# Embedding tower: leading table parts by ScalarE's rounding write, and a changed order at both ends

### What does this kernel compute?

```python
e = jnp.stack([tbl_0[ids[:, 0]], ..., tbl_25[ids[:, 25]]], axis=1)   # 2048 x 26 x 128
T = jnp.concatenate([r_dense[:, None, :], e], axis=1)                 # 2048 x 27 x 128
Z = jnp.einsum('bnd,bmd->bnm', T, T)
z = Z[:, iu0, iu1]                                                    # upper triangle, 351
h = jnp.concatenate([z, r_dense], axis=1)
h = jnp.maximum(h @ W_top1 + b_top1, 0.0)                             # 479 -> 512
h = jnp.maximum(h @ W_top2 + b_top2, 0.0)                             # 512 -> 256
y = h @ W_top3                                                        # 256 -> 1
```

### What does the change do?

Leading parts: ScalarE copies the raw table straight into the fp32r tile `tab_hi`, whose write rounds; VectorE subtracts that from the raw table. The masking pass, its three scratch places and its semaphore are gone. The freed scratch makes five places for raw tables where there were three. ScalarE copies the first five tables ahead of the first `look_out`, and the `WHOLE` tables with the others rather than after unit 0. The order of loads, of VectorE's steps in units 0 and 1, and of `gram_out` among the compares changes with it. In the last whole unit (6) the second tile's four `products` follow one another, and so do their `gram_out`. The first `layer1` of unit 0 starts behind `look(2, 2)`.

```diff
     WHOLE = (1, 3, 5)
+
+    LEADING = (0, 1, 2, 3, 4, 6, 5, 7, 8, 9)
...
         gram_flat = gram[:].rearrange("p s n q -> p (s n q)")
-        raw_slots = [table_at(spare, 0), table_at(spare, CH * D), table_at(gram_flat, 2 * CH * D)]
+        raw_slots = [table_at(spare, i * CH * D) for i in range(2)] + [table_at(gram_flat, i * CH * D) for i in range(3)]
...
         in_turn = [k for k in range(K) if k not in WHOLE]
-        raw = [whole_raw[WHOLE.index(k)] if k in WHOLE else raw_slots[in_turn.index(k) % 3] for k in range(K)]
-        top = [table_at(gram_flat, 0), table_at(gram_flat, CH * D)]
+        raw = [whole_raw[WHOLE.index(k)] if k in WHOLE else raw_slots[in_turn.index(k) % len(raw_slots)] for k in range(K)]
...
-        top.append(table_at(mlp_ps[:].rearrange("p b f q -> p (b f q)"), 0))
...
         @block.sync
         def _(sp):
             def load_raw(k):
-                if k not in WHOLE and in_turn.index(k) >= 3:
-                    sp.wait_ge(lo_ready, in_turn.index(k) - 2)
+                if k not in WHOLE and in_turn.index(k) >= len(raw_slots):
+                    sp.wait_ge(lo_ready, in_turn.index(k) - len(raw_slots) + 1)
                 src = tables[onehot[k]].rearrange("(p c) d -> p c d", c=CH)
                 sp.dma_start(raw[k][0:VP16], src[0:VP16]).then_inc(raw_landed[k], 16)
                 sp.dma_start(raw[k][VP16:VP], src[VP16:VP]).then_inc(raw_landed[k], 16)
@@ -366,20 +368,18 @@
 
             sp.dma_start(ids_first[:], ids_v[:, 0, :]).then_inc(ids_first_landed, 16)
             sp.dma_start(ids_all[:], ids_v).then_inc(ids_landed, 16)
-            for k in range(6):
+            for k in range(8):
                 load_raw(k)
             load_dense(0, 0)
-            load_raw(6)
-            load_small_weights()
-            load_raw(7)
+            load_raw(8)
             sp.wait_ge(ids_t_ready, UNITS)
             sp.dma_start(ids_rows.rearrange("u k q -> k u q"), ids_t.rearrange("k (u q) -> k u q", u=UNITS)
                          ).then_inc(ids_rows_stored, 16)
-            load_raw(8)
+            load_raw(9)
             sp.wait_ge(ids_rows_stored, 16)
             load_ids_near(1)
-            load_raw(9)
             load_dense(0, 1)
+            load_small_weights()
             load_pair_weights(2)
             for u in range(END):
                 load_dense(u + 1, 0)
...
         def _(dve):
-            def lead(k):
-
-                i = split_count(k) - 1
-                dve.wait_ge(raw_landed[k], 32)
+            def split(k):
+
+                dve.wait_ge(hi_ready, hi_count(k))
                 if k in WHOLE:
                     dve.wait_ge(hot_looked, look_count(0, k))
-                    dve.wait_ge(hi_ready, i)
-                    dve.wait_ge(lo_ready, i)
-                elif i >= 2:
-                    dve.wait_ge(hi_ready, i - 1)
-                nc.vector.tensor_scalar(top[2 if k in WHOLE else i % 2][:VP].bitcast(I32), raw[k][:VP].bitcast(I32),
-                                        -(1 << LOW_BITS), None, ALU.bitwise_and).then_inc(top_ready, 1)
-
-            def rest(k):
-
-                i = split_count(k) - 1
-                dve.wait_ge(top_ready, i + 1)
-                if k in WHOLE:
-                    dve.wait_ge(hi_ready, i + 1)
 
                 for c in range(0, CH, 2):
                     minus = nc.vector.tensor_tensor(tab_lo[:VP, k, c:c + 2], raw[k][:VP, c:c + 2],
-                                                    top[2 if k in WHOLE else i % 2][:VP, c:c + 2], ALU.subtract)
+                                                    tab_hi[:VP, k, c:c + 2].bitcast(F32), ALU.subtract)
                 minus.then_inc(lo_ready, 1)
-
-            def split(k):
-                lead(k)
-                rest(k)
...
             def gram_out(u, l, parts=range(BLOCKS)):
                 if u == 0 and l == 0:
-                    dve.wait_ge(hi_ready, len(in_turn))
+                    dve.wait_ge(lo_ready, len(in_turn))
...
@@ -552,33 +534,40 @@
             gram_out(0, 0)
             for at in range(2, 6):
                 compare(1, at)
+            split(WHOLE[0])
             dense_out(0, 1)
-            lead(WHOLE[0])
             compare(1, 6)
-            rest(WHOLE[0])
+            compare(1, 7)
             gram_out(0, 1)
-            lead(WHOLE[1])
-            compare(1, 7)
-            rest(WHOLE[1])
+            split(WHOLE[1])
             compare(1, 8)
-            lead(WHOLE[2])
+            split(WHOLE[2])
             compare(1, 9)
-            rest(WHOLE[2])
             compare(2, 0)
             dense_out(1, 0)
             compare(2, 1)
             for u in range(1, END):
 
-                for b in range(BLOCKS):
-                    gram_out(u, 0, [b])
-                    compare(u + 1, 2 + b)
+                gram_out(u, 0, (0, 1))
+                compare(u + 1, 2)
+                compare(u + 1, 3)
+                gram_out(u, 0, (2, 3))
+                compare(u + 1, 4)
+                compare(u + 1, 5)
                 compare(u + 1, 6)
                 compare(u + 1, 7)
                 dense_out(u, 1)
-                for b in range(BLOCKS):
-                    gram_out(u, 1, [b])
-                    if b < 2 or u + 2 < UNITS:
-                        compare(u + 1 + b // 2, (8 + b) % K)
+                if u + 1 < END:
+                    gram_out(u, 1, (0, 1))
+                    compare(u + 1, 8)
+                    compare(u + 1, 9)
+                    gram_out(u, 1, (2, 3))
+                    compare(u + 2, 0)
+                    compare(u + 2, 1)
+                else:
+                    gram_out(u, 1)
+                    compare(u + 1, 8)
+                    compare(u + 1, 9)
                 dense_out(u + 1, 0)
                 y_out(u - 1)
             gram_out(END, 0)
@@ -591,9 +580,8 @@
         @block.scalar
         def _(act):
             def hi_out(k):
-                i = split_count(k) - 1
-                act.wait_ge(top_ready, i + 1)
-                nc.scalar.copy(tab_hi[:VP, k], top[2 if k in WHOLE else i % 2][:VP]).then_inc(hi_ready, 1)
...
@@ -668,26 +656,26 @@
             act.wait_ge(minus_row_ready, 1)
             for j in range(K // 2):
                 spread_out(j)
-            hi_out(0)
+            for k in LEADING[:5]:
+                hi_out(k)
             look_out(0, 0)
-            hi_out(2)
             for g in range(4):
                 cnt = min(2, UNITS - 1 - 2 * g)
                 act.wait_ge(ids_turned, g + 2)
                 nc.scalar.copy(ids_t[:, (2 * g + 1) * Q:(2 * g + 1 + cnt) * Q], ids_bank(g)[0:K, 0:cnt * Q]
                                ).then_inc(ids_t_ready, cnt)
+            hi_out(6)
             look_out(0, 1)
             turn_out(0, 0, 0)
-            hi_out(4)
-            hi_out(6)
+            hi_out(5)
+            hi_out(7)
+            hi_out(8)
             look_out(0, 2)
             turn_out(0, 0, 1)
-            hi_out(7)
+            hi_out(9)
             make_relative(1)
-            hi_out(8)
             look_out(0, 3)
             turn_out(0, 0, 2)
-            hi_out(9)
             look_out(0, 4)
             turn_out(0, 0, 3)
             turn_out(0, 0, 4)
@@ -699,16 +687,13 @@
             look_out(1, 1)
             turn_out(0, 1, 3)
             turn_out(0, 1, 4)
-            hi_out(WHOLE[0])
             look_out(1, 2)
             make_relative(2)
             turn_out(1, 0, 0)
             turn_out(1, 0, 1)
-            hi_out(WHOLE[1])
             look_out(1, 3)
             turn_out(1, 0, 2)
             turn_out(1, 0, 3)
-            hi_out(WHOLE[2])
             look_out(1, 4)
             turn_out(1, 0, 4)
             look_out(1, 5)
@@ -717,9 +702,12 @@
                 look_out(u + 1, 0)
                 look_out(u + 1, 1)
                 turn_out(u, 1, 1)
-                h1_out(u - 1, 0)
+                if u > 1:
+                    h1_out(u - 1, 0)
                 turn_out(u, 1, 2)
                 look_out(u + 1, 2)
+                if u == 1:
+                    h1_out(u - 1, 0)
                 turn_out(u, 1, 3)
...
                     if u <= 1:
-                        pe.wait_ge(hi_ready, split_count(k))
-                        pe.wait_ge(lo_ready, split_count(k))
+                        pe.wait_ge(hi_ready, hi_count(k))
+                        pe.wait_ge(lo_ready, lo_count(k))
...
@@ -925,18 +913,26 @@
                 products(u, 0, 3)
                 look(u + 1, 1)
                 turn(u, 1, 1)
-                layer1(u - 1, 0, 8)
+
+                if u > 1:
+                    layer1(u - 1, 0, 8)
                 turn(u, 1, 2)
                 look(u + 1, 2)
-                layer1(u - 1, 8, 12)
+                layer1(u - 1, 8 if u > 1 else 0, 12)
                 turn(u, 1, 3)
                 turn(u, 1, 4)
                 layer1(u - 1, 12, 16)
-                products(u, 1, 0)
-                products(u, 1, 1)
-                look(u + 1, 3)
```

(28 more changed lines are left out.)

### Where does the old version spend its time?

One profiled execution on the slowest core, in us unless ns is written; L12 is line 12 of the kernel. 1 busy time (PEld: TensorE's weight loads), 2 busy tenths in 40 slices (PEclk: granted clock), 3 DMA queues, 4 the chain that ended last, 5 costly groups with the idle time before them and its releaser, 6 DMA issues.

```text
span 368.4 us, 9930 instructions
## 1 busy us (share of the span) xinstructions
PE 344.3 (93%) x4044; PEld 319.9 (87%) x4044; DVE 222.6 (60%) x815; ACT 171.6 (47%) x220; POOL 255.0 (69%) x263
## 2 busy tenths in 40 slices
PE   3998798879999999999999999999999999996997
PEld 1887698769899899999999899999999899995896
DVE  4989969876447485467457484557448484514131
ACT  5267736551463624661563534662463534362511
POOL 6778777787777777777777777777777777772000
PEclk9999999989999999999999999999999999999999
DMA  7997242354522551236322551236321532254130
GB/s 202 261 243 200 65 131 60 83 140 107 186 61 56 133 169 50 60 86 157 118 59 53 140 169 50 59 91 150 121 59 52 133 101 53 60 126 108 31 43 20
DMA packets 45878, 39.07 MB, mean 106 GB/s; under 512 B 32930, under 2 KB 39113, under 8 KB 45834
## 3 DMA queue, kind: packets, MB, share of 16 engines
q1 hardware_dynamic: 36014, 21.40, 22.1%
q0 software_dynamic: 8192, 16.79, 18.2%
q10 hardware_dynamic: 1628, 0.25, 0.5%
HBM read 32.40 MB, written 6.02 MB: 104 GB/s over the span
## 4 chain that ended last, share of the span: by engine, by line
PE 75%; DVE 8%; DMA 7%; SPq 5%; issue 2%; ACT 2%; DVEq 0%
PE look_ps L770 32%; PE mlp_ps L817 13%; PE gram_ps L797 12%; PE look_ps L780 6%; PE mlp_ps L827 6%; DVE hot L476 4%; DMA dots<-gram 3%; PE look_ps L761 3%; SPq L331 2%; SPq L346 2%; DMA w<-in_tbl_dram 2%; DVE tab_lo L458 1%; DMA w<-in_W_top_dram 1%; SPq L351 1%; DMA pairs<-dots 1%
## 5 line engine op out<-in xcount | busy, mean ns | idle before, releaser
L427 POOL DMA_INDIRECT rows<-in_tbl_dram,ids_all x240 | 237.6, 990 | 73.1 <-issue 72.2
L476 DVE TENSOR_SCALAR hot<-ids_near 125x256 fp32r<-125x256 f16 x640 | 150.1, 304 | 65.5 <-PE look_ps L770 60.3
L770 PE MATMUL look_ps<-hot,tab_hi 125*128 125x256 f32 x616 | 154.8, 291 | 7.1 <-DVE hot L476 3.6
L770 PE MATMUL look_ps<-hot,tab_lo 125*128 125x256 f32 x616 | 150.5, 284 | 0.0
L770 PEld LDWEIGHTS look_ps<-hot,tab_hi 125*128 125x128 f32 x616 | 118.5, 192 | 10.2 <-ACT T L628 3.6
L770 PEld LDWEIGHTS look_ps<-hot,tab_lo 125*128 125x128 f32 x616 | 118.7, 193 | 0.1
L628 ACT COPY T<-look_ps 128x384 f32<-128x384 f32 (+1 forms) x80 | 79.1, 1091 | 20.3 <-PE look_ps L780 19.3
L620 ACT COPY T<-look_ps 128x512 f32<-128x512 f32 x32 | 38.3, 1197 | 103.3 <-PE look_ps L770 62.7
L797 PEld LDWEIGHTS gram_ps<-T 128*54 128x54 f32 x2048 | 53.9, 130 | 9.2 <-DVE gram L500 2.6
L797 PE MATMUL gram_ps<-T 128*54 128x54 f32 x2048 | 57.7, 214 | 3.4 <-DVE gram L500 2.3
L500 DVE COPY gram<-gram_ps 128x486 f32<-128x486 f32 (+1 forms) x64 | 37.9, 598 | 17.0 <-DMA dots<-gram 8.5
(11 more groups left out here) (74 smaller groups left out, 145.5 us busy)
## 6 DMA issues: line engine op xcount, KB each, us to landing
dots<-gram SPq DMA_DIRECT2D x28, 182.2 KB
ids_near<-ids_rows SPq DMA_DIRECT2D x7, 640.0 KB, 5.9
rows<-in_tbl_dram,ids_all POOLq DMA_INDIRECT x240, 2.5
T<-in_tbl_dram SPq DMA_DIRECT2D x5, 448.0 KB
pairs<-dots SPq DMA_DIRECT2D x14, 117.0 KB
rows<-in_r_dense_dram SPq DMA_DIRECT2D x16, 64.0 KB
gram<-in_tbl_dram SPq DMA_DIRECT2D x2, 448.0 KB
pairs<-dots SPq DMA_DIRECT2D x7, 104.0 KB
```

Of the source, the lines that this page charges most:

```text
L427: pool.indirect_dma_start(rows[:, t % 2, place[n], :], None, tables[n - 1], bass.IndirectOffsetOnAxis(ap=index[:, n - 1:n].bitcast(U32), a ...
L476: eq = nc.vector.tensor_scalar(hot[:VP, at % 2, c], ids_near[:VP, u % 2, k], float(c), None, ALU.is_equal)
L770: mm = pe.matmul(dst, w[:VP, k, c], hot[:VP, slot, c], start=(c == 0 and half == 0), stop=(c == CH - 1 and half == 1))
```

### How fast was the old version?

| | |
|---|---|
| median of 3 runs | 370.04 us (368.55 to 371.23) |
| the profiled execution: its time, its span | 370.17 us, 368.4 us |
| TensorE busy | 344.3 us, 93% |
| VectorE busy | 222.6 us, 60% |
| ScalarE busy | 171.6 us, 47% |
| GpSimd busy | 255.0 us, 69% |
| a gather, from issue to landing (median) | 2.5 us |
| TensorE's share of the chain that ended last | 75% |

### What was predicted before the run?

TensorE sets the time, so only its idle stretches can be won: 5.5 us at the start and 3.0 us at the end make 8.5 us, less 1 us for GpSimd's floor, so 370.0 us falls to 362.5 us, range 360 to 367.

### What happened to the run time?

The kernel now needs 2.9% less time.

The changed kernel took 359.21 us (358.41 to 360.49), the kernel before 370.51 us (368.55 to 371.23): ratio 0.9706, interval 0.9658 to 0.9755, faster by 2.9%. On four other chips, later, the kernel before took 366.8 to 367.2 us, and on three of them the changed one was run as well: 358.2, 359.1 and 360.3 us (ratios 0.9744, 0.976 and 0.9837). There the gain is 7 to 9 us instead of 11.3. Single executions of one kernel differ by up to 8 us, because in some TensorE waits longer for a DMA or its clock falls to half for a while and in others not; a trace shows one execution.

A forecast was written before the change was run, and what follows sets the result against it.

The forecast's parts named there:

- both places: Start, TensorE waiting for VectorE between roughly 22 and 80 us: 5.5 us; end, wait for shuffled pairs near 336 us: 3.0 us.
- The early tables: Start, before the first dots: VectorE loses its masking passes of about 0.61 us each, winning 2 us on TensorE's path.
- The three late tables: Start, around the three late tables: masking passes out of PSUM, about 1.22 us each, go; 3.5 us won on TensorE's path.
- the sum: Whole kernel: 5.5 us at the start plus the 3.0 us wait at the end, 8.5 us, before the floor's deduction.
- The later first layer: Later first layer: the prediction counted nothing for it.
- The end: Last whole unit: without two compares between the dots' copies, the shuffle starts some 4 us earlier; the 3.0 us wait goes.
- GpSimd's floor: Gathers until 334.8 us, about 2.5 us landing, 22.0 us after: span not much below 359.3 us; 1 us taken off.
- The way I named to no gain: Start: VectorE's subtraction waits for ScalarE's five copies; late landings lose 3 us, eating the end's gain: 370 us.

The follow-up runs named there:

- the sooner copies: Changed kernel with the first two copies of unit 0's second-tile dots ahead of a compare: 357.83 us beside 358.22 us; on another chip 359.36 us beside 360.31 us.

### Why was the prediction partly wrong?

I forecast a fall of 7.5 us, from 370.0 to 362.5 us, with a range from 360 to 367. The kernel fell by 11.3 us in that comparison, to 359.2 us, just below the range; on three other chips it fell by 6.7 to 8.6 us. The direction and both places were right. The main cause of the gain is the masking pass taken off VectorE: with all ten passes put back as unused work the changed kernel went from 359.1 to 364.5 us (as put back, they take VectorE some 1.5 us more than those of before).

- **The early tables, 2 us forecast.** The first dots came 1.9 us earlier in the trace. Right.
- **The three late tables, 3.5 us forecast.** From the first dots of unit 0 to those of unit 1 another 4.5 us were won: 2.9 us of idle time, and 1.6 us because TensorE's clock no longer fell. Before, it waited 2.2 us for a low part, and its clock was then at half for some 3.4 us. This is the step that failed most: the sum took a wait at its own length and put the work at half clock behind it at nothing, although the granted clock of before showed the dip.
- **The later first layer, nothing forecast.** From there to the dots of unit 1's second tile 1.1 us more were won. Before, TensorE waited 0.9 us for the weights of this layer, a row that the sum left out. With the first layer put back to its old place the kernel took 359.9 us instead of 358.2 us, with a wait of 1.3 us for weights. This term was missing.
- **The end, 3 us forecast.** The dots of the last whole unit leave PSUM without compares between them, so that their shuffle starts earlier. In the two traces this gave 3.2 us: the wait for the shuffled pairs of 3.0 us is gone. By times, on other chips, the new order alone gave 0.8 and 1.2 us, and undone it cost 0.45 us on the one chip that had the changed kernel beside it. The mechanism is right; the size held in the traced executions, and not in the times of most others.
- **GpSimd's floor, 1 us taken off.** The forecast let the end of the program follow the last gather: its end at 334.8 us, 2.5 us to land and 22.0 us behind it made 359.3 us. By its own numbers that floor took nothing back, as a span of 368.4 us less 8.5 us is 359.9 us. It also counted the landing from the gather's end and not from its start (333.8 us), from which the 2.5 us run, so that it is 358.3 us. And the floor moved: in the trace after, the last gather ended at 330.9 us, and its rows were there 3 us before they were needed. Of the 4 us, 1.2 us are one gather that took 2.15 us before; most of the rest are gathers between 24 and 41 us, where those beside a masking pass took 1.3 to 1.4 us and those behind them 1.2 us, and the ones after took 0.94 to 1.03 us. Gathers do hold TensorE up elsewhere, in some executions: in one of the changed kernel a single gather took 10.6 us, TensorE waited 4.8 us for gathered rows near 70 us, and the time was 365.4 us.

The terms of the traced pair add up: 1.9 + 2.9 + 1.6 + 1.1 + 3.2, with rounding, make the 10.8 us between the spans of 368.4 and 357.6 us. Against the 8.5 us of the forecast's sum, the clock and the first layer were missing, and the floor should not have been taken off. That a fall of 7.5 us agrees with the 6.7 to 8.6 us on the other chips is luck: there the end was worth about 1 us instead of 3 us, and the missing terms made up for it. With masks, first layer and last unit put back together the kernel took 368.9 us beside 367.2 us of the kernel before, so that the loads' order, the five places and the paired copies show no share of their own. The way I named to no gain, ScalarE held up by late tables, did not come: the first dots were earlier, not later.

The Trainium skill, "TensorE: Matmul & The Clock Gate", section "Terms", puts the penalty of a throttled stretch at its length times the share of clock withheld, half here; an estimate by it for the 3.4 us is 1.7 us. TensorE's busy time over the same 450 instructions differed by 1.6 us; executions of one kernel with and without such a stretch differed by 1.3 us.

Left open: why the kernel before took 370.5 us in the first comparison and 367 us on four other chips; why the traced executions with the old order at the end wait 2 to 3 us for pairs when the times give that order about 1 us; why single gathers take 2 to 11 us; and whether it was the masking that lengthened the early gathers, since with masking in half-sized passes on the seven early tables no gather took over 1.17 us.

### What carries over to other kernels?

A wait of the engine that sets the time costs its length and the work behind it at a lower clock: read the granted clock right behind a long wait and add what is lost. When a start gets faster, look for what lands late (weights, gathered rows) and move its first use behind other work. A wait in one trace may be worth less in most executions: set its worth by times, on more than one chip.

### What did the runs show of the hardware?

- Half-clock stretches came behind waits of 1.8 to 3.4 us, but not always. With three masking passes put back TensorE waited 2.3 us for a copy and kept its full clock; with ten it waited 2.2 us for the same copy and its clock fell. Executions with ten passes had a mean clock of 0.995 five times and 1.00 four times, at 364.6 and 363.4 us in the middle.
- Gathers (0.95 us each in the median) took up to 1.43 us while VectorE ran a 0.68 us masking pass from SBUF to SBUF. The Trainium skill, "SBUF — State Buffer", section "Who interferes with whom", says that VectorE in a 2-port mode and GpSimd exclude each other for a whole instruction. The gathers of 1.43 us would agree, but no trace here tells the mode in which the pass ran; with passes of half that size the trace shows no gather over 1.17 us.
- A gathered row landed 2.6 us after its gather's start as a median. Single gathers took much longer: 4.7 us near 68 us in both traced executions with the sooner copies (their rows landed 6.2 and 6.3 us after the start), 4.5 us near 60 us with three and with ten masking passes, and 10.6 us at 30 us in one of the changed kernel. All of these ran while SyncE issued stores of dots or loads of weights; other gathers beside such issues took about 1 us, and the cause is open.
